# Moving the normalisation of the recurrence's input rows from VectorE to GpSimd

**Trace summary.** How to read it: one execution, slowest core, us unless ns; L and a number is a source line. 1 busy time by engine, 2 the same in 40 slices (tenths; PEclk the granted TensorE clock), 3 DMA queues, 4 the chain that set the end, 5 groups by cost and what they waited for, 6 DMA issues and landing times.

```text
span 1033.0 us, 21444 instructions
## 1 busy us (share of the span) xinstructions
PE 955.5 (92%) x5656; PEld 746.2 (72%) x5656; DVE 812.1 (79%) x1838; ACT 558.7 (54%) x963; POOL 616.1 (60%) x726
## 2 busy tenths in 40 slices
PE   3786599999999999769999999999999999999998
PEld 2564467777777777558777778778778777777786
DVE  5886588888888888757968878788779689689664
ACT  0443266656565666446556546556555565565554
POOL 7220667676666666366555656665656565566665
PEclk9999699999999999879999999999999999999999
DMA  9000011111101011033343243343343344443532
GB/s 355 35 0 1 15 31 29 28 28 27 29 25 31 25 29 27 6 107 122 103 138 117 97 146 126 106 138 114 123 132 111 115 131 117 123 118 105 154 129 66
DMA packets 65005, 89.33 MB, mean 86 GB/s; under 512 B 13105, under 2 KB 31665, under 8 KB 64689
## 3 DMA queue, kind: packets, MB, share of 16 engines
q1 hardware_dynamic: 64944, 88.73, 27.7%
HBM read 77.15 MB, written 3.15 MB: 78 GB/s over the span
## 4 chain that ended last, share of the span: by engine, by line
PE 35%; POOL 29%; issue 23%; DVE 7%; ACT 2%; DMA 1%; DVEq 1%; POOLq 1%; SPq 0%; ACTq 0%
POOL PRX L468 9%; POOL WL L468 9%; POOL HID L468 9%; PE PS L864 3%; PE PT L887 3%; PE PB L902 3%; PE PT L889 2%; PE PA L685 2%; PE PB L916 2%; PE PS L852 1%; PE PA L686 1%; PE PA L687 1%; PE PS L853 1%; PE PS L866 1%; PE PB L906 1%
## 5 line engine op out<-in xcount | busy, mean ns | idle before, releaser
L1471 DVE TENSOR_TENSOR BUF<-PS,CWB 128x512 f32<-128x512 f32 x256 | 175.6, 686 | 104.2 <-ACT PS L627 59.7
L1476 DVE TENSOR_TENSOR BUF<-BUF,PT 128x512 f32<-128x512 f32 x264 | 181.4, 687 | 16.2 <-POOL WL L468 3.6
L627 ACT ACTIVATE PS<-PS 128x512 f32<-128x512 f32 x256 | 149.0, 582 | 75.2 <-PE PS L687 74.9
L468 POOL TENSOR_TENSOR WL<-BUF,WH 128x512 fp32r<-128x512 f32 x88 | 115.8, 1316 | 103.5 <-ACT WH L634 103.3
L468 POOL TENSOR_TENSOR PRX<-BUF,PRX 128x512 fp32r<-128x512 f32 x88 | 114.1, 1296 | 65.1 <-ACT PRX L634 65.0
L468 POOL TENSOR_TENSOR HID<-BUF,HID 128x512 fp32r<-128x512 f32 x88 | 113.9, 1294 | 58.3 <-ACT HID L634 57.5
L1263 DVE TENSOR_REDUCE MX<-PS 128x2 f32<-128x512 f32 (+1 forms) x192 | 128.3, 686 | 7.7 <-PE PS L853 5.5
L685 PE MATMUL PS<-YHI,GUH 128*128 (+1 forms) x264 | 105.1, 398 | 6.6 <-DVE BUF L1476 6.0
L567 ACT ACTIVATE BUF<-PT 128x1536 f32<-128x1536 f32 x64 | 93.0, 1453 | 31.5 <-PE PT L889 31.5
L686 PE MATMUL PS<-YLO,GUH 128*128 (+1 forms) x264 | 104.2, 395 | 0.0
L687 PE MATMUL PS<-YHI,GUL 128*128 (+1 forms) x264 | 104.1, 394 | 0.0
(11 more groups left out here) (272 smaller groups left out, 2364.9 us busy)
## 6 DMA issues: line engine op xcount, KB each, us to landing
CWB<-CWD SPq DMA_DIRECT2D x512, 128.0 KB, 2.8
YLO<-YHI SPq DMA_DIRECT2D x256, 32.0 KB, 1.8
GUW<-gu SPq DMA_DIRECT2D x1, 4224.0 KB, 16.0
WD<-wd SPq DMA_DIRECT2D x1, 2112.0 KB, 21.3
X<-x SPq DMA_DIRECT2D x4, 512.0 KB, 5.8
out<-X SPq DMA_DIRECT2D x8, 256.0 KB, 2.8
CWD<-VP SPq DMA_DIRECT2D x16, 64.0 KB, 2.1
W<-small SPq DMA_DIRECT2D x1, 960.0 KB, 7.8
```

The lines of the kernel that those rows point to most:

```text
L468: g.tensor_tensor(PRL[u % 3], PRF[u % 3], PRH[u % 3], ALU.subtract).then_inc(e_lo, 1)
L627: s.activation(EG[u % 3] if u < PAIRS else SHARED, EG[u % 3], ACT.Silu).then_inc(e_silu, 1)
L1471: v.tensor_tensor(SIL[u % 2], EG[u % 3], CW[u % SLOTS], ALU.mult).then_inc(e_act, 1)
L1476: v.tensor_tensor(PRF[u % 3], SIL[u % 2] if u < PAIRS else SHARED, EU[u % 3], ALU.mult).then_inc(e_prod, 1)
```

**Starting point.**

| | before |
|---|---|
| median of three runs | 1034.29 us |
| profiled execution, its own time | 1034.75 us |
| its span in the trace | 1033.0 us |
| PE busy in the span | 955.5 us (92%) |
| VectorE busy | 812.1 us (79%) |
| ScalarE busy | 558.7 us (54%) |
| GpSimd busy | 616.1 us (60%) |

**Task.**

```python
def _layernorm(x, axis=-1, eps=1e-05):
    m = jnp.mean(x, axis=axis, keepdims=True)
    v = jnp.var(x, axis=axis, keepdims=True)
    return (x - m) / jnp.sqrt(v + eps)

def _L0_ffn_ref(x, wf, uf, bf, wi, ui, bi, wc, uc, bc, wo, uo, bo, in_c):
    c0 = jnp.broadcast_to(in_c, (x.shape[1], in_c.shape[0]))
    def step(c, xt):
        ft = jax.nn.sigmoid(xt @ wf.T + c @ uf.T + bf)
        it = jax.nn.sigmoid(xt @ wi.T + c @ ui.T + bi)
        gt = jnp.tanh(xt @ wc.T + c @ uc.T + bc)
        c = ft * c + it * gt
        return (c, None)
    c_final, _ = lax.scan(step, c0, x)
    return jnp.tanh(jnp.einsum('tbi,oi->tbo', x, wo) + c_final @ uo.T + bo)

x = x + _L0_attn_ref(_layernorm(x), ...)
x = x + _L0_ffn_ref(_layernorm(x), ...)     # 16 steps, each with 256 rows
x = x + _L1_attn_ref(_layernorm(x), ...)
x = x + _L1_ffn_ref(_layernorm(x), ...)
```

**Modification.** GpSimd makes the four normalising operations of chunks 2 to 7 right behind its own reciprocal root. It waits for that, and for the transposes of the chunk before, which read the same buffer. VectorE's loop loses the call that normalises; it waits, before it overwrites mean and variance, until GpSimd has used those of the chunk before. Chunks 0 and 1 are still normalised by VectorE.

```diff
@@ GpSimd: rstd_scan(c), called for c = 0 to 7 @@
                 g.tensor_tensor(RSC, VAR, EPS4[:, :], ALU.add).then_inc(b_rs, 1)
                 pool.wait_ge(b_rs, c + 1)
                 g.tensor_tensor(RSC, RSC, EPST[:, 0:4], ALU.pow).then_inc(b_rstd, 1)
+                if c < 2:
+                    return
+                pool.wait_ge(b_rstd, c + 1)
+                pool.wait_ge(tr, c)
+                for t in range(4):
+                    g.tensor_scalar(YNC[:, t * 128:(t + 1) * 128], X[:, (4 * c + t) * D:(4 * c + t + 1) * D],
+                                    MEAN[:, t:t + 1], RSC[:, t:t + 1], ALU.subtract, ALU.mult).then_inc(norm, 1)
@@ VectorE: scan_stats(c) @@
                 for t in range(4):
                     chs.did(v.bn_stats(BNC[:, t * 6:(t + 1) * 6], X[:, bass.ds((4 * c + t) * D, D)]))
                 chs.settle()
+                if not begins(c):
+                    dve.wait_ge(norm, 4 * c)
                 mean_variance(v, chs.did, chs.settle, BNC, MEAN, VAR, SPREAD).then_inc(b_var, 1)
@@ VectorE: scan_pair(p) @@
                 if ahead > 1:
                     scan_stats(p + 2)
                 scan_step(2 * p + 1)
-                if ahead > 1:
-                    scan_norm(p + 2)
```

**Estimate beforehand.** The prediction took the scan's input chain, closing every 6.55 us, as the bound. Six chunks at 0.44 us more gave 2.6 us, less about 0.3 us given back: +2.3 us, so 1036.6 us, range 1033.6 to 1040.5.

**After the run.** New time over old: 1.0155, so slower.

The changed kernel takes 1050.93 us (median of 4 runs, 1050.33 to 1053.54) against 1035.72 us for the kernel before in the same comparison (1034.13 to 1038.24): ratio 1.0155, 95% interval 1.0137 to 1.0174. The forecast was 1036.6 us with a range up to 1040.5 us. The profiled execution's span is 1048.5 us against 1033.0 us.

The account below looks back on a forecast made before the run.

Parts of the forecast that it names:

- forecast as 0.3 us: Last VectorE norm, 1.72 us beside GpSimd's weight split: the norm now precedes that split, giving back about 0.3 us.
- no VectorE time was freed: Scan: four operations, 1.11 us, leave VectorE but ran while it would have waited for the sigmoid; nothing freed on the path.
- the norm stays in the loop: Scan pair, repeating every 6.55 us: the same norm comes on GpSimd, in the same place of the input chain.
- the stages behind shift: Behind the scan: the stages just shift by the scan's sum of +2.3 us.
- the price of the norm on GpSimd: Scan, GpSimd: four normalising operations taken as 1.7 us per chunk, against 1.11 us on VectorE.
- the term for a chunk: Scan: 1.7 - 1.11 - 0.15 = 0.44 us more per chunk, 2.6 us over six chunks.
- The bracket of 1.0 to 1.7 us: Norm on GpSimd: four operations bounded by three 128x128 casts in 0.76 us and three subtractions in 1.28 us.
- the hold-up by VectorE's products: Scan: a GpSimd norm running into the three cell products is held up; L353 took 0.37 us beside L1170, 0.20 alone.
- 0.15 us to spare in the loop: Scan, ahead of low part L1151 at 64.84 us: high part ended at 64.67, cell addition at 64.81, about 0.15 us spare.
- its slower case: Norm at subtraction pace plus 0.17 us wait per operation: 2.4 us, chunk 1.1 us more, 1040.6 us; chance 0.18.

**Why the prediction was wrong.**

**The main cause.** Normalising on GpSimd takes 3.4 us for a chunk where VectorE took 1.11 us, and it lies in a loop that nothing hides: low part, statistics, variance, reciprocal root, norm, transposes, high part, low part. The pair grew with it in every variant that was run, by the same amount and 0.07 to 0.13 us more, most of which is GpSimd's later start of the norm:

| norm of one chunk | took us | more than before | pair us | more than before | kernel us |
|---|---|---|---|---|---|
| VectorE, four operations (before) | 1.11 | | 6.55 | | 1035.3 to 1036.4 |
| GpSimd, one 128x512, two constants | 1.93 | 0.82 | 7.50 | 0.95 | 1040.0 |
| GpSimd, four, one column (no multiplication) | 2.59 | 1.48 | 8.12 | 1.57 | 1044.6 |
| GpSimd, four, two constants (its shortest pair) | 2.85 | 1.74 | 8.36 | 1.81 | 1048.4 |
| GpSimd, four, one constant | 2.91 | 1.80 | 8.43 | 1.88 | 1045.4 |
| GpSimd, four, two columns (the change) | 3.42 | 2.31 | 8.94 | 2.39 | 1050.9 |

(With two constants other pairs took up to 8.67 us, and its time is above its place in the table; the mean granted clock was 0.93 there from 36 to 90 us, and 1.00 with one constant or one column. The 128x512 operation and the variants with one column and with one constant were executed once each, and executions of the kernel before differ by 5 us and more, so it is the pair and not the kernel's time that carries the table.)

With the four operations put back on VectorE, and the new wait of the statistics kept, the kernel took 1036.34 us, ratio 1.0009 (0.9997 to 1.002). So the loss goes with the moved operations.

**The sum, as it came out.** Six pairs lie between the low part of chunk 1 and that of chunk 7: 54.95 us after (38.57 to 93.52), 39.77 us before (38.63 to 78.40), 15.18 us more. Of that 6 x 2.39 = 14.34 us is the norm of 3.42 us, its later start with it, in pairs whose transposes ran at the full clock. Another 54.95 - 6 x 8.94 = 1.31 us comes on top: 0.92 us from two pairs of 9.40 us whose four transposes took 1.11 us instead of 0.66 us, and 0.39 us from two pairs (9.19 and 9.08 us) whose norm took 3.67 and 3.69 us. Against it stand 0.46 us, forecast as 0.3 us, that the kernel before lost in its last pair (7.01 us instead of 6.55), where its last norm took 1.72 us beside GpSimd's weight split.

**Right: no VectorE time was freed.** The prediction said that VectorE normalised while it would have waited for the sigmoid anyway. After the change it waits 1.73 us at that place, and the first product of the next pair's cell starts 4.60 us behind the start of the statistics, as before.

**Right: the norm stays in the loop, and the stages behind shift.** The scan ends 14.8 us later and the whole span is 15.5 us longer; the 0.7 us between the two were not traced.

**Wrong, and the step that failed: the price of the norm on GpSimd.** It was put at 1.7 us, four times the pace of a 128x128 subtraction of two tensors; 3.42 us was measured, so the term for a chunk was 0.44 us where 2.39 us came. The bracket of 1.0 to 1.7 us came from other kinds of operation, a cast (0.29 us for 128x128) and a subtraction of two tensors (0.45 us). The operation with a scalar or a column is slower than both, though it reads one tensor only: 0.54 us with one constant, 0.80 us with two columns. The kernel before has two small operations of that kind, each with one step and one constant (min, median, max ns):

```profile
L345 POOL TENSOR_SCALAR RS<-MV x4: 242/243/248, 7.5 to 14.6; 128x8 f32<-128x8 f32 x4
L402 POOL TENSOR_SCALAR RS<-MV x1: 305/305/305, 108.5 to 108.5; 128x32 f32<-128x32 f32 x1
```

From 8 to 32 elements that is a slope of 2.6 ns an element, which gives 0.22 + 128 x 2.6 ns = 0.55 us, close to the 0.54 us that one step with one constant then took. They were the rows to go by, but they would have given 2.2 us for four and not 3.42 us. The surcharges of the second step and the columns, 0.25 us for each operation, and the hold-up by VectorE's products (below) could not be read from them.

The Trainium skill, page "GPSIMD Engine Reference", section "Engine selection", prefers VectorE for elementwise work, and calls GpSimd about 2x slower for two inputs and roughly line-rate for one. Its advice is borne out here. Its grading by inputs is not: this one-input operation took 0.80 us against 0.34 us on VectorE, while GpSimd's subtraction of two tensors of the same size took 0.45 us. The measurement decides.

**Wrong: 0.15 us to spare in the loop.** The prediction read the gap between the end of the high part (ScalarE) and the start of the low part (VectorE) as slack. After the change VectorE does nothing else there and the gap is the same: the high part ends at 56.14 + 0.60 = 56.74 us, the low part starts at 56.91 us. So 0.17 us is what the step from ScalarE to VectorE takes here, and there was no slack; over six chunks that is 0.9 us of the sum.

**Half right: the hold-up by VectorE's products.** The prediction took it up only in its slower case, a norm of 2.4 us and 1040.6 us for the kernel, with 0.17 us for each of four operations; the norm took 3.42 us, so even that was too little. One operation of a block of four is lengthened as a rule, the third: in the first block it ran from 44.14 us, across three products of VectorE, and took 1.07 us, and the one ahead of it took 0.80 us. In two of the six blocks the fourth took 1.07 us as well. Over all 24 operations the mean is 0.889 us and the median 0.800 us, which makes about 24 x 0.089 = 2.1 us of the 15.2 us.

**Missed: the clock of TensorE.** The prediction had no term for it. TensorE now idles 2.2 to 2.4 us before the transposes, and around some of them the granted clock fell from 1.00 to 0.50, which is 1.2 of 2.4 GHz: in the stretches at the six transposes it was 0.50, 0.75, 1.00, 0.50, 0.69 and 1.00. Two of them (columns: stretch and its length, busy us and count of PE, weight loads, VectorE, ScalarE and GpSimd, granted clock, DMA share, GB/s):

```profile
46.00:48.20 2.20, 2.16 (x7) 1.91 (x8) 0.23 (x1) 0.75 (x2) 0.00 (x0) 0.50 0.00 0
64.60:66.30 1.70, 1.66 (x10) 1.45 (x10) 0.20 (x1) 0.96 (x3) 0.00 (x0) 1.00 0.00 0
```

The first is one of the 9.40 us pairs, with transposes of 1.11 us; in the second they took 0.66 us. The Trainium skill, page "TensorE: Matmul & The Clock Gate", Part 1, describes the low clock as the default from which activity releases the array; the trace agrees in that 0.50 stands behind idle time, and in the kernel before, without that idle time, the pairs ran at 1.00; but the idle time alone doesn't tell which transposes are slow, as 2.39 us of it stood ahead of some that took 1.11 us and of some that took 0.66 us. The slow transposes are 0.9 us of the 15.2 us, and all that goes beyond six pairs of 8.94 us is 1.3 us. When TensorE was given filler matmuls there the clock stayed at 1.00 and the kernel still took 1054.6 us; but the filler itself made the transposes start 0.94 us behind the norm instead of 0.05 us, so how much a cure of the clock alone would give was not isolated.

**What to carry to other kernels.**

Before moving an operation off an engine, look for the loop it lies in. Here VectorE was 79% busy, yet the norm ran in a gap, so what counted was only how long the norm itself takes from its last input to its first reader; tripling that cost 2.4 us on each of six chunks.

Price an operation on another engine by rows of the same kind of operation, even if they are tiny, and scale them by their slope. An operation of another kind with the same tile size misled by a factor of nearly two. Even then leave room above: the tiny rows gave 2.2 us for the four operations here, and a second step, columns in place of constants and VectorE's products made 3.42 us of it.

A gap that recurs between two engines is not slack until a row shows it smaller somewhere; it may just be the time of the hand-over.

**What the runs showed of the hardware that was not expected.**

GpSimd's TENSOR_SCALAR on fp32 rows costs more than its TENSOR_TENSOR: 0.54 us (one constant), 0.60 us (one column), 0.65 us (two constants) and 0.80 us (two columns) for 128x128, 1.93 us (two constants) for 128x512, against 0.45 us for a subtraction and 0.29 us for a cast of 128x128. From start to start the four forms take 0.61, 0.58, 0.72 and 0.78 us, so the durations alone overstate what a column costs.

Overlap with VectorE's products of two SBUF tensors lengthens some GpSimd operations and not others. Beside an idle VectorE no operation of the four forms was lengthened by more than 0.02 us. Of those that overlapped a product, the third of each block in the changed kernel took 0.26 to 0.28 us more (1.06 to 1.08 against 0.80 us), whether it began inside a product or up to 0.07 us ahead of one. With one column the fourth began 0.06 us before the end of a product, overlapped the next as well, and took the 0.60 us of an undisturbed one; there the product at 44.81 us took 0.54 instead of 0.43 us. What decides which of the two is held up was not found. The 128x512 operation overlapped two products in all six blocks, so no undisturbed one stands beside its 1.93 us.

The two engines do not shut each other out. In the changed kernel a product lay wholly inside a GpSimd operation and took the 0.43 us that it takes beside an idle GpSimd:

```profile
44.14 1.07 POOL L361 TENSOR_SCALAR ROT<-X,LN 128x128 f32<-128x128 f32 x1
44.20 0.43 DVE L1181 TENSOR_TENSOR VP<-VP 128x256 f32<-128x256 f32 x1
```
